# Another order for the last four batches of a causal attention with an FP4 feed-forward, the last feed-forward by token tile, and the first heads loaded apart

## The diff under test

The tables of batches 4 to 7 get other offsets, and batch 7 gets its own. For batch 7 gate and up products alternate by token tile (the up product has banks of its own), and gating, rounding, transposes, down product, result and store are done by token tile; batch 6's middle is rounded behind the rounding of batch 7's input and ahead of batch 7's gating. The four gathers of a batch stand in four neighbouring steps, later than before. The first eight heads of batch 0 come in two loads of four heads, each with its own semaphore.

```diff
         rest_full, mpart_step = sem("L1_rest_full"), sem("L1_mpart_step")
-        parts_sent, qk_in = sem("L1_parts_sent"), [sem(f"L1_qk_in{half}") for half in range(2)]
+        parts_sent, first_in, qk_in = sem("L1_parts_sent"), sem("L1_first_heads_in"), [sem(f"L1_qk_in{half}") for half in range(2)]
         scores_done, max_done = sem("L1_scores_done"), sem("L1_max_done")
...
-        GATHER = (-56, -54, -52, -50)
+        GATHER = (-51, -50, -49, -48)
         SHARE, TAKE, SCALE, STATS, NORM, XN = -45, -43, -41, -38, -36, -34
...
                       silu=45, up=46, gated=47, qmid=(48, 54), mid=56, down=61, fin=62)
-        DRAIN5 = dict(STEADY, qin=(35, 38), ffn_in=39, gate=40, silu=41, up=42, gated=43, qmid=(43, 48), mid=49, down=51, fin=52)
-        DRAIN6 = dict(STEADY, back=21, att=22, scale=23, stats=25, norm=26, hn=27, modulate=28, qin=(30, 33), ffn_in=34, gate=35, silu=36, up=37,
-                      gated=38, qmid=(38, 43), mid=44, down=46, fin=47)
-        POST = [STEADY] * (B - 3) + [DRAIN5, DRAIN6, DRAIN6]
+        DRAIN4 = dict(STEADY, qmid=(48, 52), mid=54, down=57, fin=58)
+        DRAIN5 = dict(STEADY, qin=(37, 39), ffn_in=41, gate=42, silu=44, up=45, gated=46, qmid=(46, 51), mid=53, down=55, fin=56)
+        DRAIN6 = dict(STEADY, att=24, scale=25, stats=27, norm=28, hn=30, modulate=31, qin=(36, 38), ffn_in=39, gate=40, silu=41, up=42,
+                      gated=43, qmid=(47, 48), mid=50, down=52, fin=52)
+        DRAIN7 = dict(out=20, back=21, att=22, scale=23, stats=25, norm=25, hn=26, modulate=27, qin=(29, 30), ffn_in=31, gate=32,
+                      silu=34, up=32, gated=34, qmid=(34, 34), mid=37, down=38, fin=39)
+        POST = [STEADY] * (B - 4) + [DRAIN4, DRAIN5, DRAIN6, DRAIN7]
+        UP_OF = lambda q: banks[2:4] if q == B - 1 else F_of(q)
+        Y_OF = lambda q: (banks[7], banks[5]) if q == B - 1 else (A_bank, A_bank)
+
+        def halves(q, c):
+
+            return q + 1 + (c if q == B - 1 else 0)
...
                 src, size = parts_dram.ap().tensor, P * S
-                for half in range(2):
-                    at, heads, row = half * HH * S, slice(half * HH, (half + 1) * HH), [[1, HH * S]]
-                    sp.dma_start(Q9[0:9 * DH, q % 3, heads, :], bass.AP(src, at, [[NH * S, 3 * DH], [0, 3]] + row)).then_inc(qk_in[half], 16)
+
+                pieces = [(0, HH, qk_in[0]), (HH, NH, qk_in[1])] if q else [(0, 4, first_in), (4, HH, qk_in[0]), (HH, NH, qk_in[1])]
+                for lo, hi, landed in pieces:
+                    at, heads, row = lo * S, slice(lo, hi), [[1, (hi - lo) * S]]
+                    sp.dma_start(Q9[0:9 * DH, q % 3, heads, :], bass.AP(src, at, [[NH * S, 3 * DH], [0, 3]] + row)).then_inc(landed, 16)
                     for i in range(3):
...
                         sp.dma_start(K9[rows, q % 3, heads, :], bass.AP(src, 3 * size + at, [[NH * S, DH], [size, 3]] + row)
-                                     ).then_inc(qk_in[half], 16)
+                                     ).then_inc(landed, 16)
...
                 sp.wait_ge(res_ready, q + 1)
-                sp.dma_start(out_v[q], res[:, q % 2, :, :]).then_inc(stored[q % 2], 16)
+                if q < B - 1:
+                    sp.dma_start(out_v[q], res[:, q % 2, :, :]).then_inc(stored[q % 2], 16)
+                else:
+                    for c in range(TB):
+                        sp.wait_ge(res_ready, halves(q, c))
+                        sp.dma_start(out_v[q, :, c, :], res[:, q % 2, c, :]).then_inc(stored[q % 2], 16)
...
             for p in range(2):
-                sp.wait_ge(stored[p], 16 * (B // 2))
+                sp.wait_ge(stored[p], 16 * (B // 2 + p))
...
                     pe.wait_ge(tails_in, 6 * 16)
-                if i % HH == 0:
+                    pe.wait_ge(first_in, 64)
+                if i == 4 or i % HH == 0 and i:
                     pe.wait_ge(qk_in[i // HH % 2], 64 * (q + 1))
...
-            def ffn_gate(q):
-                pe.wait_ge(hqT_ready, q + 1)
-                for c in range(TB):
-                    mm = pe.matmul(F_of(q)[c][:, 0:FI], hqT[:, c, :], WgT[:], start=True, stop=True)
-                mm.then_inc(gate_full, 1)
-
-            def ffn_up(q):
-                pe.wait_ge(gate_read, 2 * q + 2)
-                for c in range(TB):
-                    mm = pe.matmul(F_of(q)[c][:, 0:FI], hqT[:, c, :], WuT[:], start=True, stop=True)
-                mm.then_inc(up_full, 1)
+            def ffn_gate(q, c):
+                if c == 0:
+                    pe.wait_ge(hqT_ready, q + 1)
+                mm = pe.matmul(F_of(q)[c][:, 0:FI], hqT[:, c, :], WgT[:], start=True, stop=True)
+                if q == B - 1 or c:
+                    mm.then_inc(gate_full, 1)
+
+            def ffn_up(q, c):
+                if q < B - 1 and c == 0:
+                    pe.wait_ge(gate_read, 2 * q + 2)
+                mm = pe.matmul(UP_OF(q)[c][:, 0:FI], hqT[:, c, :], WuT[:], start=True, stop=True)
+                if q == B - 1 or c:
+                    mm.then_inc(up_full, 1)
             def ffn_mid(q, c):
+                if c == 0 or q == B - 1:
+                    pe.wait_ge(m_rounded, halves(q, c))
                 if c == 0:
-                    pe.wait_ge(m_rounded, q + 1)
                     pe.wait_ge(v_ready, min(2 * (q + 6), 2 * B))
...
-            def ffn_down(q):
-                pe.wait_ge(mT_ready, 2 * q + 2)
-                for c in range(TB):
-                    for n, (at, w) in enumerate(CH):
-                        mm = pe.matmul(A_bank[:, c * P:(c + 1) * P], mT[0:w, c, n, :], WdT[0:w, n, :],
-                                       start=(n == 0), stop=(n == 2))
-                mm.then_inc(fy_full, 1)
+            def ffn_down(q, c):
+                pe.wait_ge(mT_ready, 2 * q + (1 if q == B - 1 and c == 0 else 2))
+                for n, (at, w) in enumerate(CH):
+                    mm = pe.matmul(Y_OF(q)[c][:, c * P:(c + 1) * P], mT[0:w, c, n, :], WdT[0:w, n, :],
+                                   start=(n == 0), stop=(n == 2))
+                if q == B - 1 or c:
+                    mm.then_inc(fy_full, 1)
...
                 for q in after(g, "gate"):
-                    ffn_gate(q)
+                    for c in range(TB):
+                        ffn_gate(q, c)
+                        if q == B - 1:
+                            ffn_up(q, c)
                 for q in after(g, "up"):
-                    ffn_up(q)
+                    if q < B - 1:
+                        for c in range(TB):
+                            ffn_up(q, c)
                 for c in range(TB):
...
                         ffn_mid(q, c)
+                        if q == B - 1:
+                            ffn_down(q, c)
                 for q in after(g, "down"):
-                    ffn_down(q)
+                    if q < B - 1:
+                        for c in range(TB):
+                            ffn_down(q, c)
...
-            def result(q):
-                pool.wait_ge(fy_ready, q + 1)
-                if q >= 2:
+            def result(q, c):
+                pool.wait_ge(fy_ready, halves(q, c))
+                if q >= 2 and c == 0:
                     pool.wait_ge(stored[q % 2], 16 * (q // 2))
-                pool.tensor_tensor(res[:, q % 2, :, :], X_of(q), fy[:], ALU.add).then_inc(res_ready, 1)
+                part = slice(c, c + 1) if q == B - 1 else slice(0, TB)
+                pool.tensor_tensor(res[:, q % 2, part, :], X[:, TB * q + part.start:TB * q + part.stop, :], fy[:, part, :], ALU.add
+                                   ).then_inc(res_ready, 1)
...
                 for q in after(g, "fin", 2):
-                    result(q)
+                    for c in range(TB if q == B - 1 else 1):
+                        result(q, c)
...
             def ffn_gate(q):
-                act.wait_ge(gate_full, q + 1)
                 if q:
...
                 for c in range(TB):
+                    act.wait_ge(gate_full, halves(q, c))
                     act.activation(gate[:, c, :], F_of(q)[c][:, 0:FI], ACT.Tanh, scale=0.5).then_inc(gate_ready, 1)
...
-                x = x[:].rearrange("p c n -> p (c n)")
+                x = (x if isinstance(name, tuple) else x[:]).rearrange("p c n -> p (c n)")
                 nb = n // QBLK
...
                 wide = lambda v: v.unsqueeze(2).broadcast_to([P, nb, QBLK])
-                am, qi, sz, st = (buf[:] for buf in work[name])
+                am, qi, sz, st = (buf[:] for buf in work[name]) if isinstance(name, str) else name
                 def amplitude():
...
+            def rounding_half(c):
+
+                part = tuple(buf[:, c * n:(c + 1) * n] for buf, n in zip(work["mid"], (FI // QBLK, FI // QBLK, FI, FI)))
+                return rounding(mid[:, c:c + 1, :], FI, part, m_rounded, B - 1)
+
             def spaced(make, q, between):
...
-            def twice_silu(q):
-
-                dve.wait_ge(gate_ready, 2 * q + 2)
-                for c in range(TB):
```

(49 more changed lines are left out.)

## The computation

```python
h = _layernorm(x, axis=-1) * (1 + ca) + sa
x = x + ga * _L1_attn_ref(h, L1_attn_Wq, L1_attn_Wk, L1_attn_Wv)
h = _layernorm(x, axis=-1) * (1 + cb) + sb
x = x + gb * _L1_ffn_ref(h, L1_ffn_w_gate, L1_ffn_w_up, L1_ffn_w_down)
...
    # attention: 16 heads of 8 channels
    scores = jnp.einsum('bqhd,bkhd->bhqk', Q, K) / math.sqrt(HEAD_DIM)
    alpha = jax.nn.softmax(scores, axis=-1)
    alpha = jnp.where(causal, alpha, jnp.zeros((), dtype=alpha.dtype))
    Y = jnp.einsum('bhqk,bkhd->bqhd', alpha, V).reshape(b, n, d)
...
    def fp4_linear(x, w):
        xq = fp4_quant_dequant(x)
        wq = fp4_quant_dequant(w)
        return jnp.einsum('bsk,nk->bsn', xq, wq)
    gate = fp4_linear(x, w_gate)      # 128 -> 352
    y = fp4_linear(x, w_up)           # 128 -> 352
    h = jax.nn.silu(gate) * y
    return fp4_linear(h, w_down)      # 352 -> 128
```

## The kernel as it stood

| | us |
|---|---|
| median of 3 runs (lowest to highest) | 990.96 (988.14 to 992.35) |
| the profiled execution's own time | 990.71 |
| its span | 988.9 |
| busy in the span: PE / DVE / ACT / POOL | 758.2 / 565.1 / 430.7 / 283.8 |
| start of the first and of the last score product (line 1468) | 671.6, 901.4 |
| start of the last product of turned scores (line 1493) | 927.3 |
| mean granted TensorE clock, 880 to 900 us and 950 to 989 us | 0.74, 0.50 |

### Profiler output for the unedited kernel

One profiled execution on the slowest core, in us unless ns is written; L12 is line 12 of the kernel. 1 busy time (PEld: TensorE's weight loads), 2 busy tenths in 40 slices (PEclk: granted clock), 3 DMA queues, 4 the chain that ended last, 5 costly groups with the idle time before them and its releaser, 6 DMA issues. The chain is left out here.

```text
span 988.9 us, 29317 instructions
## 1 busy us (share of the span) xinstructions
PE 758.2 (77%) x11771; PEld 547.3 (55%) x11771; DVE 565.1 (57%) x1347; ACT 430.7 (44%) x1114; POOL 283.8 (29%) x367
## 2 busy tenths in 40 slices
PE   0499989798997989898239999625878798777643
PEld 0278867677786868686127677413444454434332
DVE  3278565656565575686623323315557887797653
ACT  0166536454544546354012323124776675545210
POOL 0211111020111111104630000153678676454420
PEclk9899979889897989798559999856898998989765
DMA  7271101001010101001164423124222211200000
GB/s 222 49 256 12 19 8 18 11 13 14 8 19 7 16 8 19 9 9 30 50 168 90 117 69 107 35 53 110 76 76 75 68 31 54 65 6 7 6 11 5
DMA packets 113565, 50.04 MB, mean 51 GB/s; under 512 B 77380, under 2 KB 107076, under 8 KB 112708
## 3 DMA queue, kind: packets, MB, share of 16 engines
q1 hardware_dynamic: 102764, 38.69, 16.3%
q10 hardware_dynamic: 8624, 5.33, 1.8%
q0 software_dynamic: 2048, 4.20, 1.5%
HBM read 34.52 MB, written 13.66 MB: 49 GB/s over the span
## 5 line engine op out<-in xcount | busy, mean ns | idle before, releaser
L717 ACT ACTIVATE probs<-bank,negmax 128x256 f32<-128x256 f32 x256 | 118.7, 472 | 81.6 <-DVE negmax L800 74.7
L1858 DVE TENSOR_REDUCE L_negmax<-bank 128x2 f32<-128x512 f32 x128 | 87.8, 691 | 69.3 <-PE bank L1468 67.1
L561 PE MATMUL bank<-VT,pT 128*32 128x64 f32 (+1 forms) x7168 | 124.4, 218 | 3.0 <-DVE om L808 2.6
L724 ACT ACTIVATE pT<-bank 128x512 f32<-128x512 f32 x128 | 76.5, 598 | 103.1 <-PE bank L538 103.0
L561 PEld LDWEIGHTS bank<-VT,pT 128*32 128x32 f32 x7168 | 106.3, 114 | 26.7 <-issue 25.4
L800 DVE TENSOR_REDUCE negmax<-bank 128x2 f32<-128x512 f32 x128 | 87.5, 684 | 49.0 <-PE bank L528 48.5
L1651 POOL TENSOR_TENSOR L_pT_masked<-L_pT,causal 128x512 f32<-128x512 f32 x64 | 84.9, 1329 | 52.3 <-ACT L_pT L1770 52.3
L528 PE MATMUL bank<-EK,Qr 128*128 128x128 f32 (+1 forms) x512 | 93.6, 330 | 0.0
L528 PEld LDWEIGHTS bank<-EK,Qr 128*128 128x128 f32 x512 | 77.4, 205 | 23.4 <-issue 23.4
L522 PE MATMUL bank<-keys,Qc 64*128 64x256 f32 x512 | 79.2, 432 | 13.6 <-DMA Qr<-queries_dram 7.7
L538 PE MATMUL bank<-ident,probs 128*128 128x128 f32 x512 | 84.2, 290 | 4.2 <-ACT pT L724 4.2
(11 more groups left out here) (238 smaller groups left out, 1260.3 us busy)
## 6 DMA issues: line engine op xcount, KB each, us to landing
Q<-qk_parts_dram SPq DMA_DIRECT2D x16, 288.0 KB
K<-qk_parts_dram SPq DMA_DIRECT2D x48, 96.0 KB
G<-mod_rows_dram SPq DMA_DIRECT2D x2, 2048.0 KB, 11.1
W_sb<-in_W12T SPq DMA_DIRECT2D x8, 512.0 KB, 4.5
Qr<-queries_dram SPq DMA_DIRECT2D x240, 4.0 KB
qk_parts_dram<-qk_parts SPq DMA_DIRECT2D x8, 384.0 KB, 2.7
expert_in<-zeros SPq DMA_DIRECT2D x8, 320.0 KB, 14.7
xe<-expert_in SPq DMA_DIRECT2D x8, 320.0 KB, 3.2
```

The lines of the kernel that those rows point to most:

```text
L561: mm = pe.matmul(O_bank[u % 2][rows, jj * P + at:jj * P + at + (QT * DH if at else 64)], pT[:, u % 2, jj, c, rows], vals, start=(n == 0 an ...
L717: a = act.activation(probs[:, u % 4, jj, :], S_bank[u % 4][:, jj * S:(jj + 1) * S], ACT.Exp, bias=negmax[:, u % 4, jj:jj + 1], accum_out=s ...
L724: act.activation(pT[:, u % 2, :, :, :], PT_bank[:].rearrange("p (j c n) -> p j c n", j=2, c=2), ACT.Identity).then_inc(pT_ready, 1)
L1858: dve.tensor_reduce(negmax[:, i // MG % 2, :, i % MG], S_bank[i % NS][:].rearrange("p (c n) -> p c n", c=TB), AX.X, ALU.max, negate=True). ...
```

## Timing with the edit

Change in run time: -1.6%.

The changed kernel takes 975.13 us (median of 4, 973.2 to 975.95); the kernel before, beside it, 991.57 us (median of 4, 988.14 to 992.35). The ratio is 0.9835, with a 95% interval from 0.9819 to 0.985: 16.4 us faster. The profiled execution took 975.95 us, its span is 974.2 us.

The account below looks back on a forecast made before the run. The prediction took the end to be set by a drain in which VectorE runs in order and each batch's feed-forward waits for it; 2.5 + 11 + 2 = 15.5 us off 990.96 gave about 976 us, range 967 to 986.

Parts of the forecast that it names:

- Batch 7's input 11 us earlier through the order: In the drain: 6.4 us of batch 6's rounding moved behind batch 7's input, 4.5 us of VectorE idle filled; 11 us.
- From there to the end 2 us less: From batch 7's input reaching the tensor engine to the end: 24.3 us instead of 26.2, batch 7 going by tile.
- The start 2.5 us, by the split load: At the attention's start: loading four heads first brings back 2.5 of the 3.98 us wait; later gathers counted as nothing.
- The other side, gathers that crowd GpSimd: GpSimd gathers delay row-maxima parts, 2.5 us in each of six batches, all given back, 991 us; within 0.5% 0.12.

## Review

### Why the prediction was right in the sum, and where its terms were off

**The main cause.** The kernel became 16.4 us faster (975.13 against 991.57 us, ratio 0.9835), and 12.6 us of it come from the drain, in which VectorE hardly waits for gates any more. From the last score product to the end VectorE idles 24.1 us instead of 36.2, at about the same 51 us of work; its waits for a gate fell from 14.5 to 1.7 us there. With the new drain alone, and the start as before, the kernel took 978.76 us (ratio 0.9873), the stretch was 74.8 us instead of 87.5, and the waits for a gate were 1.7 us. It is the order of the last batches that takes these waits away: with the order alone, batch 7 in whole, they were 2.2 us and the stretch 79.4; with batch 7 by tile and the old order they were 13.3 us and the stretch 82.2. The tiles shorten what is left: VectorE's waits for the tensor engine's products and transposes are 21.1 us with the order alone and 15.7 with both. Neither half gives it all: the two stretches are 8.1 and 5.3 us shorter than before, together little more than the 12.6 that both changes give. That the order gives more than the tiles is read from these stretches; the times of the two kernels, 979.5 and 981.17 us, do not tell them apart.

**Batch 7's input 11 us earlier through the order: right in the sum, 11.8, with other parts.** The prediction took 6.4 us of batch 6's middle rounding off the way to batch 7's input, and 4.5 us of VectorE's idle time. From the last score to the transposes of that input it was 61.27 us before and 49.48 after; VectorE's busy time there fell by 8.2 us (42.83 to 34.59) and its idle time by 3.6. So the work taken off was 1.8 us more than predicted, and why stays open; the idle time filled was 0.9 us less. The waits for a gate, up to 5.0 us at a time, became 1.1 at most. What the prediction did not say is that the last mix (the last product of probabilities and values) would come earlier by as much as the input (16.2 and 15.8 us from the same origin): batch 5's middle transposes and the transposes of batch 6's input no longer stand ahead of it on the tensor engine, but then batch 7's output waits behind their roundings on VectorE, and from the last mix to batch 7's input it is 22.5 us as against 22.1.

The 6.4 us are no gain in themselves, as the prediction's own sum has it: they return behind batch 7's input. With batch 6's rounding put back ahead of it, the kernel took 979.93 us; batch 7's input came 8.4 us later and the rest was 4.7 us shorter.

**From there to the end 2 us less: right in direction, 0.8.** 26.23 us became 25.42, not 24.3. The sum behind it held batch 6's rounding (6.4 us; measured 6.2, from 948.78 to 954.95), one tile's gating and rounding with a wait for batch 6's product (4.4 and 2; measured 6.5 to the end of the tile's rounding and 0.3 for batch 6's finish, with 1.49 us of waiting for batch 6's transposes and none for its product), the second tile (4.5; measured 5.2, to 967.05) and what follows it (7; measured 7.2). So the tiles were too cheap: without waits each took 5.0 to 5.2 us. Half of the columns do not cost half: a product of two tensors of 352 columns takes 525 ns where one of 704 takes 892, which is 79 ns more than half, and there are eleven operations in a tile (durations from the drain, from 925 us on). The Trainium skill, page "VectorE: DVE Perf Modes", section "The TRN2 errata — SBUF-src ops pay a fixed extra latency per instruction", gives (N + 151) / 0.96 ns for an fp32 addition of two tensors with N columns. Taken for a product too, it makes an estimate of 524 and 891 ns, and the trace agrees with 525 and 892.

The tensor engine's clock does not show in this term. The granted clock from batch 7's input to the end was 0.50 before (1.2 GHz) and 0.63 after, a mean over both levels. With the drain alone it was 0.57, batch 6's down product took 2.93 us in place of 1.60, and the stretch was 25.3 us all the same.

**The start 2.5 us, by the split load: the size was short, and the step was wrong.** The start gives 3.8 us (0.9873 less 0.9835 of 992 us; the two intervals, 0.9853 to 0.9893 and 0.9819 to 0.985, leave that open by 2 us or more to either side), and not by the split load alone. The prediction counted nothing for the later gathers; in fact they let the first parts be stored 2.2 us earlier, since batch 1's gathers no longer stand on GpSimd between batch 0's sum and its norm. With the load in one piece again the kernel took 974.42 us, with the gathers at their old steps 975.89: undoing one of the two costs nothing that can be told from 975.13, undoing both costs 3.6 us. At the first score one undone costs 1.9 or 2.4 us, both 6.0; the first two or so cannot be found again at the end.

**The other side, gathers that crowd GpSimd: not seen where it was feared.** The prediction feared that the gathers, ahead of the parts of the row maxima, might cost 15 us in six batches. The tensor engine's waits for these parts between 700 and 870 us were 1.3 us with the gathers in neighbouring steps and 1.1 with the old ones. What grew are its waits for the rounded inputs of four batches, 11.6 against 8.7 us, and they grew in two batches in which VectorE's last product of that rounding took 1.37 instead of 0.42 us; all waits together were 27.9 and 27.1 us, and nothing of it shows in the time (975.13 and 975.89 us).

So the sum of 15.5 us was close to the 16.4 measured because 2.5, 11 and 2 stand against 3.8, 11.8 and 0.8, and the errors of the first two terms, 2.1 us too little, are more than half made up by the third, 1.2 too much. That the sum came so close is luck in part.

### What to carry to other kernels

In a drain like this one, add up the waits of the engine that runs in order through all batches, not the length of what is moved: an order is worth the idle time that it fills, and the trace of the old kernel shows each such wait. Put a later batch's short operations in front of an earlier batch's long ones only where another engine has work to do under the long ones; and ask what else the move carries along on the other engines, here a 2.93 us product. One operation for both tiles cost less than two for one tile each (892 against 2 x 525 ns), and a gain at the head of a long pipeline has to be followed to its last unit, in more than one profile, before it is counted.

### What was not expected

The two changes of the start do not add up. A first score that is 1.9 or 2.4 us later does not move the end; one that is 6.0 us later moves it by 3.2 in the profile and 3.6 in the time. Counted from the clearing of the values' tile, with which the second layer begins, batch 0's outputs are copied at 71.1 us in the changed kernel, at 72.7 with the load in one piece, at 75.8 with the old gathers, and at 79.2 with both undone: the lateness has shrunk a little with the first, and grown with the other two. From 45 to 71 us after the clearing the granted TensorE clock was 0.96 in the changed kernel, 0.90 and 0.89 with one undone, 0.83 with both and 0.70 in the kernel before. But a low clock there is no sure mark of a late start: two kernels with the start as changed (batch 7 by tile with the old order, and batch 6's rounding put back ahead) had 0.90 as well, with the copy at 71.7. Whether the clock makes the lateness or follows from the gaps in the tensor engine's work was not tried.

Profiles of one start also differ among themselves, although these kernels have the same steps up to there. The copy of batch 4's outputs stands at 196.6 us in the changed kernel, at 195.9 with batch 7 in whole, and at 199.4 and 199.6 in the two kernels just named; the last score stands at 259.0 in the changed kernel, at 256.1 with batch 7 in whole and at 259.7 with batch 6's rounding put back. So a lead of 2 us cannot be followed through the loop from one profile to another, and where in batches 2 to 6 it is lost stays open. That the start is worth 3.8 us rests on the times.
